# A fused Perceiver layer on one core: the matrix engine's attention rounds unrolled in the program, and the small matmul ahead of each group of attention products removed

## The diff under test

`take_waits` and both of its calls go. The waits stand where they stood, so that the first score or value product of a group now comes right behind them. The loops of PE over rounds 2 to 7 become written-out rounds, in both attentions, so every semaphore value is a constant. The other engines' programs keep their loops.

```diff
-            def take_waits(free):
-
-                nc.tensor.matmul(free[:, 0:32], identb[:, :], identb[:, 0:32], start=True, stop=True)
-
             def scores(p, t):
 
                 pe.wait_ge(q_ready, t + (NB * p + 1))
@@
                 wait_if(pe, o_ready, t * 2 + (2 * NB * p - 2))
 
-                take_waits(sc[0])
                 for turn in range(2):
@@
                     pe.wait_ge(scores_read, t + (NB * p + (2 if (not isinstance(t, int) or t < NB - 1) else 1)))
-                take_waits(tr[b])
                 for bp in range(4 * g, 4 * g + 4):
@@
             cross_round(1, 1, False)
-            with rounds(pe, 1, NB // 2, banks.per(16)) as r:
-                for u in range(2):
-                    cross_round(r * 2 + u, u, True)
+            for t in range(2, NB):
+                cross_round(t, t % 2, True)
@@
             self_round(1, 1, False)
-            with rounds(pe, 1, NB // 2, banks.per(4)) as r:
-                for u in range(2):
-                    self_round(r * 2 + u, u, True)
+            for t in range(2, NB):
+                self_round(t, t % 2, True)
```

## What the kernel has to compute

```python
# cross attention, 16 heads of 64; sk = 64 causal keys matter per batch
qp = layernorm(x) @ Wq.T
k, v = split(ctx @ Wkv_expand.T, 2)
scores = where(causal, q.k / sqrt(64), min)
x = x + (softmax(scores) @ v) @ Wout.T
# self attention, 16 heads that share one key head and one value head
qkv = layernorm(x) @ w_qkv + b_qkv
x = x + (softmax(causal scores) @ v) @ w_fc + b_fc
# feed-forward, ternary weights in groups of 64
h = square(relu(x @ ternary(W_fc).T))
x = x + rms_norm(h) @ ternary(W_proj).T
```

## The kernel as it stood

| what | before |
|---|---|
| time, median of 3 | 1123.64 us (1123.35 to 1123.97) |
| the profiled execution's own time | 1122.85 us |
| its span | 1121.1 us |
| PE busy | 1044.5 us, 93% |
| weight loads of PE busy | 731.6 us, 65% |
| DVE, ACT, POOL busy | 665.2, 478.0, 288.9 us |
| granted PE clock, mean | 0.993 of full speed |

### Its profile

One profiled execution on the slowest core, in us unless ns is written; L12 is line 12 of the kernel. 1 busy time (PEld: TensorE's weight loads), 2 busy tenths in 40 slices (PEclk: granted clock), 3 DMA queues, 4 the chain that ended last, 5 costly groups with the idle time before them and its releaser, 6 DMA issues.

```text
span 1121.1 us, 20605 instructions
## 1 busy us (share of the span) xinstructions
PE 1044.5 (93%) x7884; PEld 731.6 (65%) x7884; DVE 665.2 (59%) x1207; ACT 478.0 (43%) x808; POOL 288.9 (26%) x153
## 2 busy tenths in 40 slices
PE   4899999999999999999999888888887999999998
PEld 3788888899988888899974333333333455545544
DVE  5444443543251455446369999999998765555551
ACT  3433333321123232321148666666666544444441
POOL 2100000000131101164244444444445522222220
PEclk9899999999999999999999999999999999999999
DMA  7010010142234111232142111111111323333321
GB/s 243 20 39 30 28 47 28 38 144 84 57 132 131 31 39 37 74 116 75 57 169 76 56 56 59 59 62 60 59 56 38 113 65 105 113 111 95 112 75 38
DMA packets 60319, 84.83 MB, mean 76 GB/s; under 512 B 3504, under 2 KB 48560, under 8 KB 60016
## 3 DMA queue, kind: packets, MB, share of 16 engines
q1 hardware_dynamic: 60272, 84.16, 23.7%
HBM read 71.31 MB, written 12.58 MB: 75 GB/s over the span
## 4 chain that ended last, share of the span: by engine, by line
PE 55%; issue 31%; POOL 8%; DVE 3%; ACT 1%; DMA 1%; POOLq 0%; SPq 0%; DVEq 0%; ACTq 0%
PE pj L891 17%; PE pj L709 17%; PE pj L530 12%; POOL acc L441 6%; PE tr L509 5%; PE sc L585 1%; PE sc L607 1%; POOL wpair L426 1%; POOL tern L454 1%; PE pj L842 1%; DMA ctxnat<-in_ctx 1%; DVE xt_lo L1228 1%; PE sc L517 1%; DVE stats L1257 0%; PE pj L786 0%
## 5 line engine op out<-in xcount | busy, mean ns | idle before, releaser
L891 PE MATMUL pj<-hsplit,ternT 128*128 128x512 f16 x1024 | 226.1, 379 | 0.0
L454 POOL TENSOR_TENSOR tern<-ratio,gscale 128x1024 bf16<-128x1024 bf16 x64 | 122.3, 1911 | 332.0 <-DVE ratio L1371 332.0
L709 PE MATMUL pj<-wpair,ot_hi 128*128 128x256 f32 x1024 | 187.3, 285 | 0.3 <-POOL wpair L426 0.2
L891 PEld LDWEIGHTS pj<-hsplit,ternT 128*128 128x128 bf16 x1024 | 99.5, 98 | 113.6
L709 PEld LDWEIGHTS pj<-wpair,ot_hi 128*128 128x128 f32 x1024 | 159.3, 192 | 1.4 <-POOL wpair L426 0.4
L530 PE MATMUL pj<-xt_hi,wpair 128*128 128x512 f32 x512 | 154.9, 405 | 1.9 <-DVE xt_lo L1228 1.9
L842 PE MATMUL pj<-xf_hi,ternT 128*128 128x512 f16 x512 | 154.3, 381 | 0.0
L842 PE MATMUL pj<-xf_lo,ternT 128*128 128x512 f16 x512 | 154.1, 380 | 0.0
L709 PE MATMUL pj<-wpair,ot_lo 128*128 128x256 f32 x512 | 144.8, 283 | 0.0
L1364 DVE TENSOR_REDUCE gsum<-wb 128x16 f32<-128x1024 bf16 x64 | 77.6, 1213 | 67.7 <-ACT wb L1046 67.4
L1134 ACT ACTIVATE ternT<-tr,up 128x128 bf16<-128x128 bf16 x256 | 69.7, 387 | 97.6 <-PE tr L509 97.6
(11 more groups left out here) (139 smaller groups left out, 1387.0 us busy)
## 6 DMA issues: line engine op xcount, KB each, us to landing
wf<-in_L_ffn_W_fc SPq DMA_DIRECT2D x32, 512.0 KB, 3.2
wf<-in_L_ffn_W_proj SPq DMA_DIRECT2D x32, 512.0 KB, 3.9
xs<-in_x SPq DMA_DIRECT2D x2, 2048.0 KB, 13.5
wnat<-in_L_xattn_Wq SPq DMA_DIRECT2D x8, 512.0 KB, 3.3
wnat<-in_L_xattn_Wout SPq DMA_DIRECT2D x8, 512.0 KB, 3.3
xs<-in_x SPq DMA_DIRECT2D x4, 1024.0 KB, 10.6
wnat<-in_L_attn_w_qkv SPq DMA_DIRECT2D x8, 512.0 KB, 4.1
residual_spill<-xs SPq DMA_DIRECT2D x1, 4096.0 KB, 12.3
```

The source lines that it names most:

```text
L454: nc.gpsimd.tensor_tensor(tern[u][:, :, :], ratio[:, :, :], gscale[u][:, :].unsqueeze(2).to_broadcast([P, GR, GROUP]), ALU.mult).then_inc( ...
L709: last = nc.tensor.matmul(part, ot[op][:, k, i * P:(i + 1) * P], wpair[pair % 2][:, :, wp, k, :], start=(k == 0 and op == wp and i % 2 == ...
L891: last = nc.tensor.matmul(pj[s][n][:, :], ternT[u][:, k, :], hsplit[:, blk, part, n * BANK:(n + 1) * BANK], start=(blk == 0 and part == 0) ...
```

## Timing with the edit

Change in run time: -0.48%.

| what | before | after |
|---|---|---|
| time, median of 7 runs each | 1123.97 us | 1118.56 us (1115.83 to 1120.71) |
| ratio, 95% interval | | 0.9952 (0.994 to 0.9965) |
| span of the profiled execution | 1121.1 us | 1117.1 us |
| PE products in the profile | 7884 | 7836 |
| granted PE clock, mean of the profiled execution | 0.993 | 0.993 |

The kernel became faster by 0.5%. The interval is that of a gain of 3.9 to 6.7 us.

The account below looks back on a forecast made before the run. The prediction took the matrix engine as the limit: 48 tiny products at 0.12 us give 5.8 us, less about 0.5 us for exposed remainders, so 5.3 us off and 1118.3 us, between 1116.8 and 1121.8, with 0.82 for faster by over 0.2%.

Parts of the forecast that it names:

- The engine that bounds: Attention rounds: the matrix engine itself is the limit, cross rounds 23.51 us apart; later stages move earlier by the same amount.
- Writing out the loop brings nothing by itself: Matrix engine's round loops: branch and register waits cost nothing visible, as both 23.51 us steps are equal to 0.01 us.
- Each tiny product costs 0.12 us, 48 of them 5.8 us less 0.5: Ahead of score and value groups: weight load exposed by short products, 5.8 us at most, 0.5 off for remainders, 5.3 us.
- The reading that the switch stays exposed behind a full-size product and only neighbouring value groups gain: Entry to 64x64 products: weight load may stay exposed behind full-size ones, for about 1121.8 us; no chance of its own.
- Slower by stalls of the longer program or of the waits: At the 48 places: issue stalls of some 0.15 us each, time near 1125 us; chance of slower 0.05.

## Afterwards

### Why the time came out as forecast, and the reason did not

**The main cause.** The matrix engine pays for changing between 128x128 and 64x64 products. The gain comes mostly from one place in a round: the tiny full-size product that stood between the two groups of 32 value products. With that one alone removed, 16 of the 48 of which 12 stood between two such groups, a cross round went from 23.51 to 23.23 us and a self round from 15.67 to 15.39, and the kernel from 1123.35 to 1119.12 us (interval of the ratio 0.994 to 0.9974). That is 12 x 0.28 = 3.4 us of the 4.3 us that the twelve full rounds gave in all. With all 48 tiny products kept but put on 64x64 of the array, the kernel still took only 1119.48 us; with them kept at 128x128, in the float32 of the small products, it took 1130.91 us in one run, of which a start that came 1.5 us later is only a part. So it is the size of the pieces, not the number of tiny products, their length or their type. The Trainium skill says in TensorEngine Tiling (Array Packing), section Tiling Modes, that "Changing tiling mode (not just tile) drains the TensorE". These runs agree in that a change of size costs time (0.28 us for a full-size tiny product between small ones) and a tiny product of the same size hardly any (about 0.03 us), though no record here shows a drain as such.

**The engine that bounds: right.** The forecast took the matrix engine as the limit of the attention rounds, with no wait for another engine of any size. After the change the rounds went 0.38 us (cross) and 0.34 us (self) faster, and the profiled span became 4.0 us shorter: 6 x 0.72 = 4.3 us, and some 0.3 us outside these rounds, less a start that came 0.3 us later and 0.3 us lost in the feed-forward block. So the later stages did move with this engine, though not by quite the same amount as was forecast.

**Writing out the loop brings nothing by itself: right.** This was read from score products that came 23.51 us apart whether or not the loop turned between them. With the rounds written out and the tiny products kept, the kernel took 1123.42 us, ratio 1.0002 (0.9992 to 1.0011), and a round 23.51 us.

**Each tiny product costs 0.12 us, 48 of them 5.8 us less 0.5: the step that failed.** The start of the first real product, 0.12 us behind the tiny one's, was taken as the price of the tiny one at every place, and put down to a weight load that so short a product can't hide, while a 512-column product would. But most of that delay is there without it. After the change the first value product still comes about 0.09 us late behind a 512-column product (0.55 us after a pair that takes 0.46), so a removal there gave about 0.03 to 0.05 us. The load of that product's weights began only with the product, after 0.35 us in which no weights were loaded, so behind a 512-column product it was not hidden. In the middle of the values the price was more than double the forecast one: the tiny product delayed what followed it by 0.12 us, and the way into it from the small products cost as well, which the forecast did not count: 32 value products up to the tiny one took 0.62 us, where 32 more in a row take about 0.46. 64 value products in a row take 1.09 us, and took 1.37 with the tiny product between them, so it cost 0.28.

**Why the total was right all the same.** Two errors met: 36 places worth far less than 0.12 us, and 12 worth 0.28. What the rows give, 12 x 0.28 us, about 0.9 us from the 24 others in the twelve rounds and some 0.3 us from the 12 outside them, is 4.6 us, against the 5.3 us of the forecast. The medians differ by 5.4 us (1123.97 and 1118.56), nearer to the forecast than the profiles are, but the interval of 3.9 to 6.7 us holds both sums. Runs of the changed kernel alone lie 4.9 us apart, so the 0.8 us between the rows' sum and the medians isn't assigned to any cause. The granted clock may have a part in it. At a mean of 0.993, which both profiled executions had, the kernel before took 1123.01 to 1124.83 us in its runs beside the experiments (at 0.996 it took 1121.86 to 1122.06) and the changed one 1118.88 and 1120.71; four of the seven runs of the changed kernel had 0.995 to 0.997 and took 1115.83 to 1118.56. The reading that the switch stays exposed behind a full-size product and only neighbouring value groups gain was named as a possibility, at 1121.8 us. It was the right mechanism, and its price was too small: the removal of the middle tiny products alone gave 1119.12 us.

**Slower by stalls of the longer program or of the waits: did not happen.** From 50 to 500 us, which holds all rounds of both attentions, the trace after the change has one wait of the products for another engine that is longer than 0.3 us: 1.5 us for the queries, ahead of the last score products. It was there before with the same 1.5 us.

**What stays open.** The loops kept with the tiny products gone was not tried, so no run shows whether waits on a register's value ahead of the small products would cost anything. Rows and columns of the tiny product were changed only together, and its weights with them. So the runs don't tell whether any change of size costs or only that to the whole array, nor whether the time goes to the change itself or to weight loads that can't run ahead across it.

### What to carry to other kernels

Price a small product by the difference that its removal makes to the stretch around it, from the last product ahead to the first one behind, and not by the step to its successor: part of that step can be the successor's own. Where groups of pieces of one array size follow each other, keep everything between them at that size; a helper product of 32 columns and full size cost 0.28 us between 64x64 products, and about 0.03 us at their size. Count the places where a size change is added, not the instructions.

### What the runs showed of the hardware

A 64x64 float32 value product advances the engine by 0.0144 us inside a group: 32 of them up to the next full-size product took about 0.63 us and 64 took 1.09, so 32 more cost 0.46. The same two figures leave 0.17 us for the way out of a group, counted to the start of that product, and the way in behind a 512-column product is about 0.09 us. A 32-column product in float32 at full size is recorded as two products, and cost 0.11 us more than the bf16 one ahead of the first value group (0.23 and 0.12 us) and 0.21 us more between the two.
